# A decoder layer on one core: keys projected at the end of the tile, dt exponentials and second-half copies one step later, GpSimd's products later, transfers reordered

### Which function is being tuned?

```python
x_ssm, res = split(x @ W_in.T)
x_ssm = silu(causal_conv4(x_ssm) + b_conv)
B = (x_ssm @ W_x.T)[:, 16:]
dt = softplus(x_ssm @ W_dt.T + b_dt)
h = exp(dt * A) * h + dt * B * x_ssm      # per token, 512 channels x 16 states
y = (h.sum(-1) + D * x_ssm) * silu(res)
x = layernorm(x + y @ W_out.T)
q, k, v = x @ w_q + b_q, ctx @ w_k + b_k, ctx @ w_v + b_v   # 16 heads of 16, causal
x = layernorm(x + softmax(q k^T / 4) v @ w_o + b_o)
x = layernorm(x + quant_linear(relu(quant_linear(x, w1, b1)), w2, b2))
```

### What was edited?

The first two of the four key and value projections (the values, numbers 0 and 1) move from slots 0 and 24 to 24 and 26, the last two (the keys, 2 and 3) from 44 and 46 to 60 and 62. The starts of the front's chunks, of the dt chunks and of B move by one or two slots. ScalarE copies the second half (res) at piece 5 in place of 4 and takes the first dt exponential at piece 2 in place of 1. GpSimd's silu products come at pieces 12, 10, 12, 10 in place of 10, its dt products at pieces 6, 8, 8, 8 in place of 6, and its bias add at step 12 in place of 9. In the queue the spreads of B come directly behind its store, and the context load and the key blocks of sequence 0 go last.

```diff
-        FRONT_AT = (8, 19, 28, 39)
+        FRONT_AT = (6, 18, 28, 40)
         RES = 3
-        FRONT_PIECES = 11
-        KV_AT = {0: 0, 24: 1, 44: 2, 46: 3}
-        DT_AT = (53, 2, 13, 33)
-        DT_PIECES = 7
-        B_AT = 51
+        FRONT_PIECES = 13
+        SILU = (12, 10, 12, 10)
+        KV_AT = {24: 0, 26: 1, 60: 2, 62: 3}
+        DT_AT = (54, 0, 12, 34)
+        DT_PIECES = 9
+        DT_X = (6, 8, 8, 8)
+        B_AT = 52
...
-        STATS1, RS1, X1, X1_BIAS, X1T, X1T_COPY, Q, Q_COPY = 6, 7, 8, 9, 10, 11, 12, 13
+        STATS1, RS1, X1, X1_BIAS, X1T, X1T_COPY, Q, Q_COPY = 6, 7, 8, 12, 10, 11, 12, 13
...
                 if has_next:
                     store_b(t.next())
-                    sp.wait_ge(kv_full, C * t.t + C)
-                    load_ctx(t.next())
-                    spread_b(t.next(), 0, False)
-                    spread_b(t.next(), 1, False)
-                key_blocks(t, 0)
+                    for g in range(3):
+                        spread_b(t.next(), g, False)
                 if has_prev:
                     store_x2(a, 1)
+                if has_next:
+                    spread_b(t.next(), 3, False)
+                if has_prev:
                     sp.wait_ge(x1_done, B * t.t)
                     load_xres(t)
                 if has_next:
-                    spread_b(t.next(), 2, False)
-                    spread_b(t.next(), 3, False)
+                    sp.wait_ge(kv_full, C * t.t + C)
+                    load_ctx(t.next())
+                key_blocks(t, 0)
...
-                            if piece == 10:
+                            if piece == SILU[chunk]:
                                 silu(t.next(), chunk, has_prev)
                     at = dt_piece(p)
-                    if at and at[1] == 6 and (has_next or not at[2]):
+                    if at and at[1] == DT_X[at[0]] and (has_next or not at[2]):
                         dt_x(t.next() if at[2] else t, at[0])
...
-                if piece == RES + 1:
+                if piece == RES + 2:
                     act.wait_ge(rp_full, j + 1)
                     nc.scalar.copy(z[:, 1, :], fb[:, :]).then_inc(res_copied, 1)
...
-                if piece == 1:
+                if piece == 2:
                     act.wait_ge(dtp_full, j + 1)
                     act.wait_ge(dt_done, j)
                     nc.scalar.activation(e2[:, :], fb[:, :], ACT.Exp, bias=bdt[:, c:c + 1]).then_inc(dt_exp, 1)
...
-            def front_bank_free(t, p, has_next):
+            def front_bank_free(t, p, has_next, has_prev):
...
-                    used += [(B_AT, "B", 0)]
+                    used += [(B_AT, "B", 0), (DT_AT[0], "next dt", 0)]
                 before = sorted(x for x in used if x[0] < p)
-                _, kind, i = before[-1] if before else (0, "dt", 0)
+                if not before:
+                    if has_prev:
+                        pe.wait_ge(kv_copied, C * t.t)
+                    else:
+                        pe.wait_ge(dt_done, 1)
+                    return
+                _, kind, i = before[-1]
...
+                elif kind == "next dt":
+                    pe.wait_ge(dt_done, C * t.next().t + 1)
```

More of the change, by code:

```diff
@@ L881, in _ @@
             act.wait_ge(consts_v, N_CONSTS_V)
-            for piece in (1, 4):
+            for piece in (2, 4):
                 dt_stage(FIRST, 0, piece, False)
@@ L1503, in step @@
                             if piece == 0:
-                                front_bank_free(t, p, has_next)
+                                front_bank_free(t, p, has_next, has_prev)
                                 x_half(t.next(), chunk)
                             if piece == RES:
-                                front_bank_free(t, p, has_next)
+                                front_bank_free(t, p, has_next, has_prev)
                                 res_half(t.next(), chunk)
                     if p in KV_AT:
-                        front_bank_free(t, p, has_next)
+                        front_bank_free(t, p, has_next, has_prev)
                         keys_values(t, KV_AT[p])
                     if p == B_AT and has_next:
-                        front_bank_free(t, p, has_next)
+                        front_bank_free(t, p, has_next, has_prev)
                         b_proj(t.next())
```

### Where does the old version spend its time?

The page is one execution under the profiler, slowest core; times in us unless marked ns, Lnnn a source line. Parts: engine busy times, 40 slices in busy tenths (PEclk is TensorE's granted clock), DMA queues, the critical chain, the costliest instruction groups (busy, mean ns, idle before and its releaser), DMA issues. The chain is left out here.

```text
span 1408.7 us, 21937 instructions
## 1 busy us (share of the span) xinstructions
PE 1141.0 (81%) x6553; PEld 727.1 (52%) x6562; DVE 1132.6 (80%) x1554; ACT 932.4 (66%) x2030; POOL 951.9 (68%) x724
## 2 busy tenths in 40 slices
PE   5577679799979997898879897998788787858775
PEld 1244445465646564565556555665566464533333
DVE  4497888789878997789869987998799777348898
ACT  5365567667866776668767876786667565654574
POOL 2599999687968796769777976787688650000354
PEclk9788899999989999899999999999999999978998
DMA  5300400022002200220022002200220203100012
GB/s 174 135 1 0 139 20 5 9 89 93 9 9 92 91 8 8 81 98 9 7 83 99 9 7 83 84 9 7 84 84 10 73 12 114 34 23 1 1 46 74
DMA packets 50370, 70.85 MB, mean 50 GB/s; under 512 B 13008, under 2 KB 41040, under 8 KB 46160
## 3 DMA queue, kind: packets, MB, share of 16 engines
q1 hardware_dynamic: 50256, 69.47, 14.3%
HBM read 56.58 MB, written 8.65 MB: 46 GB/s over the span
## 5 line engine op out<-in xcount | busy, mean ns | idle before, releaser
L646 POOL TENSOR_TENSOR u<-v,Bb 128x512 f32<-128x512 f32 x512 | 682.3, 1351 | 191.5 <-DVE he L1049 174.6
L1049 DVE TENSOR_TENSOR_SCAN he<-bank,u 128x512 f32<-128x512 f32 x512 | 607.9, 1210 | 103.4 <-ACT bank L794 59.9
L794 ACT ACTIVATE bank<-dt,A 128x508 f32<-128x508 f32 x512 | 352.9, 696 | 122.9 <-DVE he L1049 116.2
L1348 PE MATMUL bank<-identf,he 128*128 128x128 f32 x1792 | 248.8, 285 | 9.7 <-POOL he L650 6.8
L1348 PEld LDWEIGHTS bank<-identf,he 128*128 128x128 f32 x1792 | 221.0, 149 | 64.4 <-issue 43.9
L817 ACT ACTIVATE Pr<-bank,nmax 128x128 f32<-128x128 f32 x512 | 147.1, 379 | 25.6 <-DVE nmax L1092 25.6
L1399 PE MATMUL bank<-KB,x1T 128*128 128x512 f32 x256 | 141.6, 635 | 13.7 <-ACT x1T L840 8.3
L1341 PE MATMUL bank<-xg,w_dt 128*128 128x512 f32 x256 | 121.5, 618 | 6.5 <-DVE Va L1036 5.2
L1092 DVE TENSOR_REDUCE nmax<-bank 128x4 f32<-128x512 f32 x128 | 86.2, 674 | 35.0 <-PE bank L1400 34.6
L1014 DVE SCALAR_TENSOR_TENSOR zz<-pad,cw,zz 128x512 f32<-128x512 f32 x90 | 82.1, 912 | 18.4 <-ACT zz L749 18.3
L630 POOL TENSOR_TENSOR xg<-zz,sg 128x1024 f32<-128x1024 f32 x30 | 70.9, 2363 | 33.6 <-ACT sg L763 33.6
(11 more groups left out here) (156 smaller groups left out, 1761.2 us busy)
## 6 DMA issues: line engine op xcount, KB each, us to landing
Bb<-b_rows SPq DMA_DIRECT2D x32, 1024.0 KB, 7.8
KB<-kT SPq DMA_DIRECT2D x512, 8.0 KB, 1.8
xT<-in_xT SPq DMA_DIRECT2D x8, 512.0 KB, 8.5
ctxT<-in_ctxT SPq DMA_DIRECT2D x8, 512.0 KB, 3.8
xres<-in_x SPq DMA_DIRECT2D x8, 512.0 KB, 4.5
x_rows<-x SPq DMA_DIRECT2D x32, 128.0 KB, 1.8
Bb<-x_rows SPq DMA_DIRECT2D x8, 512.0 KB, 7.7
xg<-in_w SPq DMA_DIRECT2D x2, 1024.0 KB, 7.1
```

What stands on the lines that cost most here:

```text
L646: nc.gpsimd.tensor_tensor(u[:, n % 4, :], v[:, c % 2, :], Bb[:, n, :], ALU.mult).then_inc(u_done, 1)
L794: nc.scalar.activation(dA[n % 2][:, :].rearrange("p (b l) -> p b l", b=B)[:, :, 1:], dt[:, c % 2, :].rearrange("p (b l) -> p b l", b=B)[:, ...
L1049: nc.vector.tensor_tensor_scan(he[:, n % 8, :], dA[n % 2][:, :], u[:, n % 4, :], 0.0, ALU.mult, ALU.add)\
L1348: ins = mm(ysum[:, b * L:b * L + L], he[:, state, b * L:b * L + L], identf[:, :], is_transpose=True, start=False, stop=last and b == B - 1)
```

### How long did it take before?

| What | Value |
|---|---|
| time, median of 3 runs | 1403.58 us (1398.5 to 1406.28) |
| time of the profiled execution | 1410.51 us |
| its span | 1408.7 us |
| TensorE (PE) busy | 1141.0 us, 81% |
| VectorE (DVE) busy | 1132.6 us, 80% |
| GpSimd (POOL) busy | 951.9 us, 68% |
| ScalarE (ACT) busy | 932.4 us, 66% |
| mean granted TensorE clock | 0.921 |

### What did the forecast say?

The prediction took the chain of 64 scans per tile on VectorE as the bound. Its terms: 1403.6 - 34 (key copy) - 8 (dt exponential) - 4 (value adds) + 8 (given back) = 1365.6 us; predicted 1366 us, range 1342 to 1392.

### Did it help?

The edit saved 4.0% of the run time.

| What | Before | After |
|---|---|---|
| time, median of 4 runs each | 1404.93 us (1398.5 to 1409.12) | 1348.14 us (1347.55 to 1348.81) |
| ratio, 95% interval | 1 | 0.9599 (0.957 to 0.9628) |
| span of the profiled execution | 1408.7 us | 1346.5 us |
| first scan starts, last scan starts | 55.1, 1153.6 us | 54.0, 1092.7 us |
| mean granted TensorE clock | 0.921 | 0.943 |

The kernel became faster by 56.8 us. All of it lies between the first and the last scan: 1153.6 - 55.1 = 1098.5 us before, 1092.7 - 54.0 = 1038.7 us after. What follows the last scan took 255.1 us before and 253.8 after, so the later key blocks of the last tile cost nothing that shows. The first scan starts at 55 us, so the tiles begin there and not at about 150 us.

A forecast was written before the change was run, and what follows sets the result against it.

The forecast's parts named there:

- The key copy's wait reaches the scans and goes away: Slot 45: ScalarE's first key copy waits 39.3 us for key blocks, scans stand too; at slots 60 and 62 blocks have landed.
- Its size, 34 us, 4.9 us in each of seven tiles: Time predicted back from moving the key copies about fifteen slots later: 34 us, 4.9 us in each of seven tiles.
- The value adds, 4 us: Value adds wait 11.4 us, partly for the crowded bank at the tile's start; 4 us predicted back.
- The later dt exponential, 8 us: ScalarE's dt exponentials wait 49.5 us for projection matmuls; one slot later covers about 2.1 us of each; 8 us predicted back.
- GpSimd's new order brings nothing: GpSimd mostly waits for the scans, so its new order was predicted to bring nothing by itself.
- 8 us given back at the end of the tile and at the end of the kernel: Predicted loss of 8 us: bank uses crowd the tile's end, and the last tile's key blocks start after its last slot.
- The way to the other side: dt behind the keys comes so late that the kernel gets slower: One bank chains keys and dt; scans stand 1.5 us more in eight tiles, about 1416 us; chance of slower 0.06.

### Why was the prediction right, and where its sizes were wrong?

The main cause of the 56.8 us is that the wait of ScalarE's first key copy for the key blocks of the tile before is gone. With nothing but that wait taken away (the key blocks filled from another buffer, so that the kernel does not compute the layer's attention), all parts at their old slots, the kernel took 1355.55 us against 1403.73, 48.2 us less. The rest of the change covers part of the same cost in another way: with the keys alone put back to slots 45 and 47 in the changed kernel the time rose by only 10.4 us, to 1358.55. There the copy stood one slot later than in the kernel before, ScalarE waited 21.5 us for the blocks and not 39.3, and the second key copy waited in one tile and not in seven. Which other part gives how much of what is kept there was not separated.

- **The key copy's wait reaches the scans and goes away.** Right. ScalarE stood 39.3 us in seven tiles before and not at all after. The decays it makes are one slot ahead, so the scans stood too: 50.6 us for ScalarE before, and 24.1 with only that wait gone.
- **Its size, 34 us, 4.9 us in each of seven tiles.** Too small; this is the term that was mis-sized. The measured worth is 48.2 us, 6.9 a tile. The prediction counted one stop of the scans. The timeline of one tile before the change shows two: 4.82 us, and 2.14 us when the second key copy waited for its matmuls. These were late and slow: TensorE had idled 7.36 us behind the first copy, its granted clock was 1.00 before and 0.50 (1.2 GHz) after the stop, and the key matmuls took 841 ns in the mean, against 606 ns with the wait gone. The second projection's four matmuls took 3.70 us there; four of 606 ns would be 2.4, so by this estimate the clock is 1.3 us of each tile's stop. The Trainium skill, page "TensorE: Matmul & The Clock Gate", section "HAM oscillation — how this bites in real kernels", tells of the same sequence: matmuls, a wait, and the next matmuls start at the low clock. The trace agrees, in all seven tiles.
- **The value adds, 4 us.** Too small as well. With keys, values and queue moved and nothing else the kernel took 1340.57 us, 15 us less than with the wait alone gone. The value adds' wait was 8.8 us with the wait alone gone (11.4 before) and 0.4 in that kernel, and the slots 0 to 3, where the first value projection had stood, took 6.22 us in place of 7.45, about 9 us over seven tiles. So the values' place may give more than half of the 15 us, but it was not run alone: the keys' new place and the queue's order are in the same step, and the split stays open.
- **The later dt exponential, 8 us.** Wrong by itself. Added to the moved keys, values and queue it changed nothing: 1340.77 against 1340.57 us. ScalarE's wait for the dt matmuls did fall, from 52.8 to 13.5 us, and the scans' wait for ScalarE from 22.8 to 8.9, but VectorE then stood 13.6 us for TensorE ahead of the second residual (0.6 before), and ScalarE 27.2 us ahead of the copies of the turned exponentials (5.4 before). The step that failed was to take what is left of the scans' wait for ScalarE as time to be had. The prediction named the scans on VectorE as the bound, busy 817.42 us, though TensorE was busy 827.73 of the same 962 us. With the keys moved TensorE was busy 828.81 of 920 us from 180 to 1100 us, and VectorE 825.98: the 14 us that the scans no longer stood for ScalarE, VectorE stood for TensorE. That a full TensorE sets the pace there fits these rows; no run here changes TensorE's work alone. In the full change, where front and dt start at other slots, taking the exponential and the res copy one step earlier again cost 13 us (1361.09); the two were not separated there, so how much of this is the exponential's stays open.
- **GpSimd's new order brings nothing.** Wrong: it costs. The prediction took the order as free because GpSimd mostly waits for the scans, and it did: 168.2 us before the change. With the old order of the silu products, the dt products and the bias add put back in the changed kernel, it took 1339.3 us, 8.8 us less. The cause stays open. The last steps of the norms took 41.7 us with the later order and 37.2 with the earlier one, but VectorE's whole busy time was 1136.9 and 1137.9 us, so this is made up elsewhere. What is left to see is TensorE's wait for the last silu product, 16.3 against 12.9 us.
- **8 us given back at the end of the tile and at the end of the kernel.** The end of the kernel cost nothing: 253.8 us after the last scan against 255.1. The crowding inside the tile is real: slots 52 to 63 took 27.4 us against 24.1. With the keys at 60 and 62 and the old starts of front and dt they took 24.3, and with the new starts and the keys back at 45 and 47 they took 25.0. So it takes both together, as the prediction had it, which named all the bank's uses there. But the loss is 3.3 us a tile at the end and 1.2 at the start, and not 8 us in all; other slots gained more.
- **The way to the other side: dt behind the keys comes so late that the kernel gets slower.** It did not happen. The first four slots of a tile took 1.2 us more than before with the whole change, but 1.7 us less with keys, values and queue moved alone.

In the order in which the runs add the parts, the sum is 48 us for the wait, 15 for the rest of keys, values and queue, and 8 lost by the other steps together: 55 of 57 us. In another order the parts would get other shares, as the keys put back alone show. The prediction's 38 us were right in direction and main cause; the two terms for keys and values were too small by 25 us together, and the 8 us for the exponential were not there. The 8 us given back and the 8 us lost by the other steps agree by chance: the prediction gave them back for the crowding and the end of the kernel, and the runs lay them to the steps behind the move, GpSimd's order above all.

### What carries over to other kernels?

A copy that may overwrite a buffer only when many small transfers have read it stops its whole engine, and through a shared PSUM bank the next engine as well: count each engine's stop, the low clock after TensorE's idling, and the second copy, not only the first wait. Move such a copy to where the transfers have long landed before anything finer is tuned: here that move with the values took 63 us and the other rearrangements lost 8 again. Before a wait in front of an off-path instruction is counted as time, look at how busy the engine is that ends it; 39 us of such a wait vanished here and the time stayed. And what a part is worth depends on the others: taking the wait away gave 48 us in the old schedule, and putting the keys back cost 10 us in the new one.

### What did the runs show of the hardware?

The convolution's step on VectorE and GpSimd's operations take longer when they meet. The convolution's step took 930 ns in the mean with keys, values and queue alone moved and 1045 ns with the full change, where it is the same instruction on the same tiles, and GpSimd's pair add 1269 and 1380 ns. Keys, values and queue alone, VectorE and GpSimd from 170 to 1080 us:

```profile
L1015 DVE SCALAR_TENSOR_TENSOR zz<-pad,cw,zz 128x512 f32<-128x512 f32 x72 | 66.9, 930 | 3.8 <-ACT zz L750 3.8
...
L651 POOL TENSOR_TENSOR he<-he 128x512 f32<-128x512 f32 x56 | 71.1, 1269 | 0.0
```

The full change, the same:

```profile
L1017 DVE SCALAR_TENSOR_TENSOR zz<-pad,cw,zz 128x512 f32<-128x512 f32 x72 | 75.2, 1045 | 2.6 <-ACT zz L752 2.5
...
L653 POOL TENSOR_TENSOR he<-he 128x512 f32<-128x512 f32 x55 | 75.9, 1380 | 0.0
```

One meeting in the kernel after, VectorE's rows and then GpSimd's (start us, length us, from 727 us):

```profile
727.08 1.53 DVE L1017 SCALAR_TENSOR_TENSOR zz<-pad,cw,zz 128x512 f32<-128x512 f32 x1
...
726.80 1.26 POOL L649 TENSOR_TENSOR u<-v,Bb 128x512 f32<-128x512 f32 x1
728.03 1.71 POOL L653 TENSOR_TENSOR he<-he 128x512 f32<-128x512 f32 x1
```

The convolution's step started while a GpSimd product was running and ended 0.55 us behind the product's end; the pair add that started in the meantime ended 1.13 us behind the step's end. In that trace all 50 steps longer than 0.76 us started during a GpSimd operation and ended 0.545 to 0.554 us behind its end, and in the kernel with keys, values and queue alone all 38 did, at 0.546 to 0.556 us. The shortest steps took 0.72 us. So the step's length is set by where in GpSimd's operation it starts.

The longer steps are 8.3 us more of VectorE's time. With GpSimd's order alone put back the step stayed at 1059 ns, and with the dt exponential and the res copy one step earlier at 1035, so it is laid to the new start slots, which both kept. It did not show in the time: the first of these two kernels took 1339.3 us, no more than the one with keys, values and queue alone and its shorter steps (1340.57). The Trainium skill, page "SBUF — State Buffer", section "SBUF: two separate sides", says that a VectorE operation with two SBUF inputs and a GpSimd operation that reads SBUF exclude each other for an instruction at a time; both of these read two SBUF tiles, and the ends of the steps agree with that, though a step ended 0.55 us behind GpSimd's operation and not its own 0.72.
